# Gates of the last four graphs as three and one, layer 3 as a pair and two lone graphs, and another order of loading and masking

### Which function is being tuned?

```python
# layer 0: attention
s = ((x @ W) @ x.T) * adj
x = norm(x + softmax(where(mask, s, -1e30)) @ x)
# layer 1: graph convolution
x = norm(x + adj @ (x @ weight) + bias)
# layer 2: convolution along the nodes, message passing, gates
h = relu(bn1(conv1(x.T)))                 # one tap
x_conv = relu(bn2(conv2(h)) + x.T).T      # 17 taps
A = exp(-dist(s)) ; s = x @ w_se.T + b_se
x_nmp = A @ relu(x @ w_msg.T + b_msg)
r, z = sigmoid(gi_r + gh_r), sigmoid(gi_z + gh_z)   # gi from x_conv, x_nmp; gh from x
x = norm(x + (1 - z) * tanh(gi_n + r * gh_n) + z * x)
# layer 3: normalised adjacency
x = norm(x + relu((d[:, None] * adj * d[None, :]) @ (x @ W.T + b)))   # d = degree ** -0.5
```

### What was edited?

- Loading: `w0` is first in SyncE's queue, and `XT`, `ADJ`, `X`, `ADJT` of the first group come one by one, with other loads between them. ScalarE's queue keeps the first group's mask row and `rows_in`.
- Masks: only the first group's mask is spread by a matmul. The other three come by a DMA that broadcasts the row to 128 partitions, and GpSimd turns them into `mask_add`.
- Last group: gates of graphs 12 to 14 and of graph 15; from the transposes of y on, 12 and 13 as a pair and 14 and 15 alone. Before, both were two pairs.
- `root_norm` is split in `root` (the power) and `shift_mean`, and what VectorE normalises itself has no `shift_mean`.
- The lists of all five engines are reordered.

```diff
-BACK = [(0, 4), (4, 8), (8, 12), (12, 14), (14, 16)]
+BACK = [(0, 4), (4, 8), (8, 12), (12, 15), (15, 16)]
+THIRD = [(0, 4), (4, 8), (8, 12), (12, 14), (14, 15), (15, 16)]
...
+            def load_mask(g):
+                sp.dma_start(mask_ints(g), mask_d[:, g * W:(g + 1) * W].broadcast_to((P, W))).then_inc(s_masks_in[g], 16)
...
-            load_part(0, XT, ADJ)
-            load_part(0, X, X)
-            load_part(0, ADJT, ADJT)
+            sp.dma_start(w0[:, :], w0_d).then_inc(s_w0, 16)
+            load_part(XT)
+            load_part(ADJ)
             sp.dma_start(matrices[:, 0:4 * P], matrices_d[:, 0:4 * P]).then_inc(s_matrices, 16)
+            load_part(X)
             sp.dma_start(staging[:, 0:U_IH_CONV * P], conv_d).then_inc(s_conv_w, 16)
+            load_part(ADJT)
...
-            interp(0, 2); interp(2, 4); scores(0, 2); spread_mask(0); scores(2, 4); spread_mask(1); turn_prob(0, 2)
-            spread_mask(2); attend(0, 2); turn_prob(2, 4); spread_rows(); attend(2, 4); spread_mask(3); aggregate(0, 2)
...
-            pass_messages(3); weigh3(8, 12); gates_x(12, 14); gates_nmp(12, 14); aggregate3(8, 12); gates_conv(12, 14)
-            gates_x(14, 16); gates_nmp(14, 16); gates_conv(14, 16); turn_y(12, 14); weigh3(12, 14); turn_y(14, 16)
-            weigh3(14, 16); aggregate3(12, 14); aggregate3(14, 16)
+            spread_mask(); interp(0, 2); interp(2, 4); scores(0, 2); scores(2, 4); spread_rows(); turn_prob(0, 2)
+            attend(0, 2); turn_prob(2, 4); attend(2, 4); aggregate(0, 2); aggregate(2, 4); weigh1(0, 2); weigh1(2, 4)
...
+            turn_v(3); taps(3, 16, 20); weigh3(8, 12); distance(3); taps(3, 20, 26); aggregate3(8, 12); pass_messages(3)
+            gates_x(12, 15); gates_nmp(12, 15); gates_conv(12, 15); gates_x(15, 16); gates_nmp(15, 16)
+            gates_conv(15, 16); turn_y(12, 14); turn_y(14, 15); weigh3(12, 14); weigh3(14, 15); turn_y(15, 16)
+            weigh3(15, 16); aggregate3(12, 14); aggregate3(14, 15); aggregate3(15, 16)
...
+            def expand_mask(g):
+
+                pool.wait_ge(s_masks_in[g], 16)
+                pool.tensor_scalar(mask_add[:, g * W:(g + 1) * W], mask_ints(g), 0, MASKED, ALU.is_equal, ALU.mult).then_inc(s_mask_far, 1)
```

More of the change, by code:

```diff
@@ L68, in mid, with third @@
     return max(0, -(-q // Q))
+def third(q):
+    return sum(a < q for a, _ in THIRD)
 def back(q):
@@ L170, in four_gnn_layers @@
         lin3_d = sb("lin3_d", [W])
+        mask_row = lin3_d[0:1, :].bitcast(I32)
         res3 = sb("res3", [W])
@@ L202, in turn_bank, with mask_ints @@
         def turn_bank(a):
-            return ps_1 if a == LAST[0] else ps_3
+            return {14: ps_r, 15: ps_1}.get(a, ps_3)
         def bank3(a):
-            return ps_0 if a == LAST[0] else ps_n if a >= GRAPHS - Q else ps_3
-        def mask_bank(g):
-            return (ps_2, ps_h, ps_n, ps_z)[g]
+            return {12: ps_n, 14: ps_z, 15: ps_0}.get(a, ps_3)
+        def mask_ints(g):
+            return mask_add[:, g * W:(g + 1) * W].bitcast(I32)
         def earlier(bank_of, pieces, a):
@@ L220, in four_gnn_layers @@
         s_in = [sem(f"s_in{g}") for g in range(GROUPS)]
-        s_first_scores, s_first_x, s_first_adjt = sem("s_first_scores"), sem("s_first_x"), sem("s_first_adjt")
-        s_first = {XT: s_first_scores, ADJ: s_first_scores, X: s_first_x, ADJT: s_first_adjt}
+        s_first = {kind: sem(f"s_first_{name}") for kind, name in ((X, "x"), (XT, "xt"), (ADJ, "adj"), (ADJT, "adjt"))}
         s_mask_in, s_rows_in, s_w_se = sem("s_mask_in"), sem("s_rows_in"), sem("s_w_se")
+        s_masks_in = [sem(f"s_masks_in{g}") for g in range(GROUPS)]
+        s_mask_far = sem("s_mask_far")
         s_one_row, s_mask_bits, s_maskps, s_rowsps = sem("s_one_row"), sem("s_mask_bits"), sem("s_maskps"), sem("s_rowsps")
@@ L277, in pieces_to, with by_vector, shifts_to @@
         def pieces_to(i, q):
-            return front(q) if i < 2 else back(q)
+            return front(q) if i < 2 else third(q)
+        def by_vector(i, a):
+            return a < Q if i < 2 else i == 3 and a == GRAPHS - 1
+        def shifts_to(i, q):
+            pieces = FRONT if i < 2 else THIRD
+            return sum(a < q and not by_vector(i, a) for a, _ in pieces)
         def slot(i, q):
@@ L351, in _, with load_part @@
         def _(sp):
-            def load_part(g, first, last):
-                sp.dma_start(inputs[:, g, first:last + 1, :].rearrange("p k c -> p (k c)"),
-                             inputs_d[g * P:(g + 1) * P, first * W:(last + 1) * W]).then_inc(s_first[last], 16)
+            def load_part(kind):
+                sp.dma_start(inputs[:, 0, kind, :], inputs_d[0:P, kind * W:(kind + 1) * W]).then_inc(s_first[kind], 16)
+            def load_mask(g):
+                sp.dma_start(mask_ints(g), mask_d[:, g * W:(g + 1) * W].broadcast_to((P, W))).then_inc(s_masks_in[g], 16)
             def load(g):
                 sp.dma_start(inputs[:, g, :, :].rearrange("p k c -> p (k c)"), inputs_d[g * P:(g + 1) * P, :]).then_inc(s_in[g], 16)
-            load_part(0, XT, ADJ)
-            load_part(0, X, X)
-            load_part(0, ADJT, ADJT)
+            sp.dma_start(w0[:, :], w0_d).then_inc(s_w0, 16)
+            load_part(XT)
+            load_part(ADJ)
             sp.dma_start(matrices[:, 0:4 * P], matrices_d[:, 0:4 * P]).then_inc(s_matrices, 16)
+            load_part(X)
             sp.dma_start(staging[:, 0:U_IH_CONV * P], conv_d).then_inc(s_conv_w, 16)
+            load_part(ADJT)
+            sp.dma_start(vecs[:, :], vecs_d).then_inc(s_vecs, 16)
             sp.dma_start(matrices[:, 4 * P:4 * P + SE], matrices_d[:, 4 * P:4 * P + SE]).then_inc(s_w_se, 16)
             load(1)
+            load_mask(1)
             sp.dma_start(staging[:, U_IH_CONV * P:U_SUM * P], gates_d).then_inc(s_gates_w, 16)
             load(2)
-            sp.wait_ge(s_mask_bits, 1)
+            load_mask(2)
             load(3)
-            for a, b in BACK:
+            load_mask(3)
+            for a, b in THIRD:
                 g = a // Q
-                sp.wait_ge(*((s_x4_last, b - a) if (a, b) == LAST else (s_x4, b)))
+                sp.wait_ge(*((s_x4_last, 1) if by_vector(3, a) else (s_x4, b)))
                 sp.nop(nofuse=True)
                 sp.dma_start(out_d[g * P:(g + 1) * P, cols(a, b)], x4[:, cols(a, b)]).then_inc(s_store, 16)
-            sp.wait_ge(s_store, 16 * len(BACK))
+            sp.wait_ge(s_store, 16 * len(THIRD))
         @block.tensor
@@ L387, in split_product, with spread_mask @@
                 return pe.matmul(ps, wl, hi, start=False, stop=stop)
[L389 to L394, removed]
+            def spread_mask():
+                pe.wait_ge(s_one_row, 1)
+                pe.wait_ge(s_mask_bits, 1)
+                pe.matmul(ps_2[:, :], one_row[:, :], mask_bits, start=True, stop=True).then_inc(s_maskps, 1)
             def spread_rows():
@@ L400, in spread_rows @@
                 pe.wait_ge(s_mask, 1)
-                pe.matmul(mask_bank(0)[:, 0:3 * P + SE], one_row[:, :].bitcast(F32), rows_in[:, :], start=True, stop=True).then_inc(s_rowsps, 1)
+                pe.matmul(ps_2[:, 0:3 * P + SE], one_row[:, :].bitcast(F32), rows_in[:, :], start=True, stop=True).then_inc(s_rowsps, 1)
             def interp(a, b):
@@ L597, in turn_y @@
                 pe.wait_ge(s_y, back(b))
-                if a == LAST[0]:
+                if a >= GRAPHS - 2:
                     pe.wait_ge(s_gr, back(b))
                 else:
-                    free(pe, s_relu3, back(earlier(turn_bank, BACK, a)))
+                    free(pe, s_relu3, third(earlier(turn_bank, THIRD, a)))
                 for q in range(a, b):
@@ new lines, in _ @@
+            interp(4, 8); scores(4, 8); centred_weights(); turn_prob(4, 8); turn_x2(0); attend(4, 8); interp(8, 12)
+            conv1(0); scores(8, 12); message(0); taps(0, 0, 4); taps(0, 4, 6); taps(0, 6, 10); turn_prob(8, 12)
+            taps(0, 10, 16); turn_v(0); aggregate(4, 8); attend(8, 12); weigh1(4, 8); distance(0); taps(0, 16, 26)
+            pass_messages(0); gates_x(0, 4); interp(12, 16); aggregate(8, 12); turn_x2(1); gates_nmp(0, 4); conv1(1)
+            gates_conv(0, 4); weigh1(8, 12); scores(12, 16); message(1); taps(1, 0, 2); taps(1, 2, 4); taps(1, 4, 12)
@@ new lines, in _ @@
+            turn_prob(12, 16); turn_v(1); turn_y(0, 4); taps(1, 12, 18); attend(12, 16); distance(1); taps(1, 18, 22)
+            taps(1, 22, 26); pass_messages(1); gates_x(4, 8); turn_x2(2); gates_nmp(4, 8); gates_conv(4, 8); conv1(2)
+            weigh3(0, 4); aggregate(12, 16); message(2); aggregate3(0, 4); taps(2, 0, 6); taps(2, 6, 10); turn_v(2)
+            turn_y(4, 8); weigh1(12, 16); distance(2); taps(2, 10, 12); taps(2, 12, 16); taps(2, 16, 20)
+            pass_messages(2); gates_x(8, 12); turn_x2(3); weigh3(4, 8); taps(2, 20, 26); aggregate3(4, 8); conv1(3)
@@ L662, in high_parts, with take_mask @@
                 act.copy(units(w_hi, i), units(staging, i)).then_inc(s_whi, 1)
```

(81 more changed lines are left out.)

108 lines of the change are left out of this document (22 added, 86 removed).

### What did one profiled run look like?

One profiled execution on the slowest core, in us unless ns is written; L12 is line 12 of the kernel. 1 busy time (PEld: TensorE's weight loads), 2 busy tenths in 40 slices (PEclk: granted clock), 3 DMA queues, 4 the chain that ended last, 5 costly groups with the idle time before them and its releaser, 6 DMA issues.

```text
span 150.5 us, 2704 instructions; the slowest of 8 cores (147.8 to 150.5 us)
## 1 busy us (share of the span) xinstructions
PE 124.6 (83%) x805; PEld 108.4 (72%) x805; DVE 90.8 (60%) x330; ACT 81.4 (54%) x189; POOL 79.2 (53%) x161
## 2 busy tenths in 40 slices
PE   0097949779999999999999999999999999982510
PEld 0064528436998998899997889998889999971400
DVE  0124353898798934578787059737449686597561
ACT  3015661249795498854367980633968075851702
POOL 7005029712899870695067648266082876235422
PEclk9999999999999999999999999999999999999555
DMA  2999993000000000000000000000000100100102
GB/s 55 197 302 307 326 360 131 2 0 0 7 2 0 4 0 0 0 0 7 0 0 0 0 0 4 0 2 0 0 7 8 64 0 4 68 2 0 72 0 70
DMA packets 2466, 7.52 MB, mean 50 GB/s; under 512 B 530, under 2 KB 915, under 8 KB 1939
## 3 DMA queue, kind: packets, MB, share of 16 engines
q1 hardware_dynamic: 2160, 7.28, 15.3%
q10 hardware_dynamic: 292, 0.08, 0.3%
HBM read 6.31 MB, written 1.05 MB: 49 GB/s over the span
## 4 chain that ended last, share of the span: by engine, by line
PE 69%; issue 10%; POOL 7%; DMA 5%; DVE 4%; ACT 2%; DVEq 0%; POOLq 0%; ACTq 0%
PE ps_n L385 6%; PE ps_n L387 6%; PE ps_n L386 6%; DMA w<-in_w 5%; PE ps_r L385 4%; PE ps_r L386 4%; PE ps_r L387 4%; POOL rstd L1171 4%; PE ps L445 3%; PE ps L452 2%; PE ps L513 2%; PE ps L434 2%; PE ps L616 2%; PE ps_h L385 1%; PE ps_z L387 1%
## 5 line engine op out<-in xcount | busy, mean ns | idle before, releaser
L1171 POOL TENSOR_TENSOR rstd<-var,half 128x4 f32<-128x4 f32 (+1 forms) x20 | 17.9, 895 | 23.7 <-DVE var L867 15.7
L792 ACT ACTIVATE x<-res,shift,rstd 128x128 f32<-128x128 f32 x38 | 15.8, 491 | 10.3 <-POOL shift L1177 10.3
L385 PE MATMUL ps_n<-h_hi,w_hi 128*128 128x256 f32 x72 | 21.1, 293 | 0.3 <-issue 0.3
L387 PE MATMUL ps_n<-h_hi,w_lo 128*128 128x256 f32 x72 | 20.5, 285 | 0.0
L386 PE MATMUL ps_n<-h_lo,w_hi 128*128 128x256 f32 x72 | 20.5, 285 | 0.0
L385 PEld LDWEIGHTS ps_n<-h_hi,w_hi 128*128 128x128 f32 x72 | 13.6, 189 | 1.0 <-issue 1.0
L386 PEld LDWEIGHTS ps_n<-h_lo,w_hi 128*128 128x128 f32 x72 | 13.6, 189 | 0.1
L387 PEld LDWEIGHTS ps_n<-h_hi,w_lo 128*128 128x128 f32 x72 | 13.6, 189 | 0.0
L852 DVE BATCH_NORM_STATS2 stats<-res 128x6 f32<-128x128 f32 x48 | 10.7, 281 | 0.4
L1199 POOL TENSOR_TENSOR h_lo<-h,h_hi 128x512 fp32r<-128x512 f32 x3 | 4.2, 1397 | 11.9 <-ACT h_hi L726 11.9
L385 PE MATMUL ps_r<-h_hi,w_hi 128*128 128x264 f32 x32 | 9.7, 302 | 0.0
(11 more groups left out here) (267 smaller groups left out, 400.4 us busy)
## 6 DMA issues: line engine op xcount, KB each, us to landing
inputs<-in_inputs SPq DMA_DIRECT2D x3, 1024.0 KB, 17.4
staging<-in_conv SPq DMA_DIRECT2D x1, 1152.0 KB, 12.5
out<-x SPq DMA_DIRECT2D x3, 256.0 KB, 2.0
staging<-in_gates SPq DMA_DIRECT2D x1, 576.0 KB, 14.9
inputs<-in_inputs SPq DMA_DIRECT2D x1, 512.0 KB, 6.7
inputs<-in_inputs SPq DMA_DIRECT2D x2, 256.0 KB, 8.6
matrices<-in_matrices SPq DMA_DIRECT2D x1, 256.0 KB, 8.9
out<-x SPq DMA_DIRECT2D x2, 128.0 KB, 1.8
```

The lines of the kernel that those rows point to most:

```text
L385: pe.matmul(ps, wh, hi, start=start, stop=False)
L387: return pe.matmul(ps, wl, hi, start=False, stop=stop)
L792: act.activation((col2 if i == 0 else col)(out, q), (col2 if i < 2 else col)(src, q), ACT.Identity, bias=shift[i][:, j:j + 1], scale=rstd[ ...
L1171: pool.tensor_tensor(rstd[i][:, c], var[i][:, c], half[:, 0:b - a], ALU.pow).then_inc(s_rstd[i], 1)
```

### How fast was the old version?

| | |
|---|---|
| time, median of 3 | 152.59 us (152.45 to 152.66) |
| the profiled execution | 152.34 us; its slowest core spans 150.5 us |
| TensorE matmul busy | 124.6 us, 83% |
| VectorE, ScalarE, GpSimd busy | 90.8, 81.4, 79.2 us |
| first matmul starts at | 7.63 us |
| DMA | 7.52 MB |

### What was predicted before the run?

It took w0's arrival and a chain of short steps to bound the start, TensorE 62 to 126 us, a chain through all engines the end. 152.6 - 3.3 (start) + 1.1 (end) = 150.4 us, range 147.9 to 152.9.

### What happened to the run time?

Run time went up by 1.0%.

The changed kernel took 154.07 us (153.83 to 154.10, 4 runs) beside 152.52 us for the kernel before on the same chip: ratio 1.0103, with a 95% interval of 1.0079 to 1.0127. It is slower, by about 1.6 us. The slowest core spans 152.3 us instead of 150.5.

What follows compares the result with a forecast made beforehand.

Steps and rivals of the forecast that it cites:

- Of these 4.2 us I let 3.3 reach the end: Start: w0 about 2 us earlier plus 2.2 us from three mask spreads leaving TensorE; 3.3 us of it kept.
- the full middle: 62 to 126 us: TensorE busy 63.48 of 64 us, so the start's win is kept if split weights are ready.
- one of its two terms: Start: first matmul about 2 us earlier with w0 leading the queue; the other term is 2.2 us from mask spreads.
- neither of the two prices: Last gates, lone graph's 27 products: 0.06 us each, 1.6 us in all, or 0.22 us each, 5.9 us; about half each.
- Three graphs go at 0.17 us as estimated: Last gates: products of three graphs at about 0.17 us make 4.7 us, 1.4 later than the first pair.
- the 1.1 us in the sum: End: split gates and two more powers against shorter vector steps cost 0 to 3 us, 1.1 in the middle.
- The sentence on the strongest way to slower: Lone graph's products at f32 pace, gates ending 4 us later, start's gain 2.5 us or less: about 153.7 us; slower 0.14.
- Its second condition: Start's gain held up by the weight splits to 2.5 us or less.

### Why was the prediction wrong?

The forecast was 150.4 us with a range up to 152.9 and 80% on faster. The time is 154.07, 1% slower than the kernel before (152.52 us on the same chip).

**The main cause: the opening gave back its lead.** Up to the first aggregation of layer 1 the changed kernel is 2.8 us ahead on the median core (18.87 us instead of 21.66). From there to the first gates it needs 4.0 us more for the same work (33.69 us plus 1.75 us of moved work, against 31.47). The traces and runs show three parts of this and of what follows:

- VectorE starts the layer 1 norms of the first group 9.9 us after that aggregation begins instead of 6.4 (medians). Two things stand in front of them: GpSimd's first mask expansion of 1.95 us, ahead of the powers that the norms need, and the logits of graphs 4 to 7 on VectorE itself. Take one away and the other still holds them. With the old order of the calls and the expansions kept, the norms start 9.3 us after it and the kernel takes 154.00 us; with the expansions left out and the new order kept they start 10.0 us after it.
- TensorE, which waits longer, then has its granted clock at the half level for 3.4 us on five cores and for 6.8 us on three (30.6 to 37.4 us on the slowest, where the attend of four graphs takes 2.04 us and not 1.05). The three longer falls go with 1.0 us more to the first gates. With matmuls whose result nobody reads put in TensorE's waits, cores without the fall needed 32.0 us and cores with 3.4 us of it 33.3.
- The third expansion pushes a GpSimd addition beside a VectorE operation that TensorE waits for, which then takes 1.78 us instead of 0.69. With the expansions left out this is gone on every core, and the stretch between the first and the last gates is 1.2 us shorter (73.21 us instead of 74.39).

The ratio to the kernel before is 1.0103 for the changed kernel, 1.0016 and 1.0031 with two sets of unread matmuls, 0.9986 without the expansions (the masks of 12 of 16 graphs left out), and 0.9875, or 150.07 us, with the larger set of matmuls and without the expansions. Together the two edits take back 2.4 of the 4.0 us lost in the opening and the 1.2 us behind it.

**The step that failed: "Of these 4.2 us I let 3.3 reach the end".** The prediction took it that what the start wins is kept, from the full middle, where TensorE is busy 63.5 of 64 us. That was true of the middle: the stretch between the first and the last gates takes 71.7 us for equal work, as before. But a lead at 20 us has to get through the stretch from 20 to 50 us first, and there several engines take turns. The three expansions were named as a reason to keep 3.3 and not 4.2 us, without a price, while the list put one straight in front of the powers that layer 1 waits for. The new order in that stretch and the clock were not in the sum at all. In place of 3.3 us kept, the lead of 2.8 us was followed by a loss of 4.0.

**The start: one of its two terms did not come.** 2 us were expected from w0 (64 KB) at the head of the queue, and 2.2 us from three mask spreads fewer on TensorE. w0 did land in 2.2 us instead of 6.9, but the first product of the graphs then waited 2.9 us for the inputs and began at 7.36 us instead of 7.63 on the slowest core, and on the median core at 7.22 instead of 6.83. On the slowest core the queues moved about 1 MB in the first 8 us in both kernels, so the input was no earlier for being split. From the first product to the aggregation cores that ran at the half pace throughout need 13.0 us instead of 15.3, and cores with an early stretch of full clock 11.3 to 11.6 instead of 13.9. At equal clock that is 2.3 to 2.6 us less, as expected for the spreads. The early stretch is worth 1.4 us to a core that has it, and six cores had it and not two, which nothing in the sum foresaw.

**The lone graph's products: neither of the two prices.** The prediction gave half a chance each to 0.06 us and to 0.22 us per product of 128 columns. The timeline of the changed kernel shows starts 0.11 to 0.12 us apart at full clock, hardly less than at 256 columns:

```profile
134.50 0.28 PE L408 MATMUL ps<-x2T_hi,w_hi 128*128 128x128 f32 x1
134.61 0.27 PE L409 MATMUL ps<-x2T_lo,w_hi 128*128 128x128 f32 x1
134.72 0.28 PE L410 MATMUL ps<-x2T_hi,w_lo 128*128 128x128 f32 x1
```

Three graphs go at 0.17 us as estimated. The Trainium skill, page "TensorE: Matmul & The Clock Gate", section "Wait — 56ns, not 53.3ns?", gives 55.6 ns between the starts of matmuls of 128 columns at full clock; these three-product chains in fp32r do not agree, with 0.11 us, and the measurement decides. The page's figure is for back-to-back matmuls; here each product also has a weight load of its own. The gates cost 1.0 us more, and what follows them 1.5 us less, because the last piece's vector steps work on one graph. So the end brought about 0.5 us and did not cost the 1.1 us in the sum: this term was 1.6 us too high, and hid a part of the loss in the opening. With the gates in pairs again the part behind them took 16.55 us instead of 14.96, and the time did not change (ratio 1.0128).

**The sentence on the strongest way to slower named 153.7 us, close to the time, but by the wrong mechanism.** It had the gates end 4 us later by the price of narrow products. They do end 3.3 us later on the slowest core (137.4 instead of 134.0), but all except 1.0 us of it is lateness carried in from the opening and one moved aggregation. Its second condition, a gain at the start held up on the way, was the real one, but by the norms and the clock and not by the weight splits that it named. Its own terms, 4 us later and 2.5 us kept, also give 154.1 and not 153.7.

**The clock.** On the slowest core TensorE is idle for 1.1 of the 2 us before 30 us and then at the half level until 37.4 us. The Trainium skill, same page, section "What's actually happening", says that the half rate is the state of an engine at rest and that activity lifts it; the traces agree: extra matmuls whose result nobody reads made the kernel 1.1 to 1.3 us faster, and with them and without the expansions four of the eight cores had the full clock through the whole stretch. In the kernel before every core runs at the half pace until 24.9 to 28.9 us, and all take 31.5 us to the first gates: there TensorE waits for others anyway. Two of its cores show a mean granted clock of 0.914 and the others 0.96, which is no sign of a slower clock: the records of the others begin only where the clock rises, and the two had an early stretch at the full level and have the shortest spans (147.8 and 148.7 us).

What stays open: 1.6 of the 4.0 us lost in the opening are still lost with the clock up and the expansions gone, where the norms start 9.6 us after the aggregation. The new order, with the logits ahead of the norms, is the obvious suspect, but the old order without the expansions was not run. An expansion on another engine, or the masks spread as before with the rest of the change kept, was not tried either.

### What carries over to other kernels?

A gain at the start reaches the end only through every stretch that follows; where TensorE is not yet full, look at which engine the freed time meets next, and do not read it from the stretch where TensorE is. Moving a small job from a full engine to an idle one is free only if it lands in the idle time: three expansions of 1.95 us cost 1.8 us because they came when GpSimd was wanted. When two things can hold up the same step, taking away one shows nothing; take away both. Where a reordering lengthens TensorE's waits, look for a fall of the clock behind them (3.4 us at the half level cost 1.0 to 1.3 us here), and test it by putting unread matmuls into the waits.

### What did the runs show of the hardware that was not expected?

- Adding work to TensorE made the kernel faster: 1.0016 with about 4 us of unread matmuls against 1.0103 without.
- A chained product in fp32r takes 0.11 us at 128 columns and 0.12 at 256; from there it grows (0.17 at 384). Below 256 columns nothing was saved here.
- Putting a small load first in the queue made that load fast (2.2 instead of 6.9 us to landing) and the 256 KB behind it no faster; it landed just before 7.36 us.
- The half clock before 25 to 29 us cost the kernel before nothing behind the first aggregation: interp of four graphs took 1.92 us on one core and 1.02 on another, and both had their first gates 31.5 us after aggregate. In 30 to 38 us the same loss doubled the time of matmuls that others wait for. In these traces it has a price only where TensorE is the last to be ready.
- The granted clock reads 1.00 where a core has no record yet. The durations of equal matmuls (1.91 against 1.02 us) tell the level there.
- A VectorE operation on 512 columns with two inputs in SBUF took 1.78 us instead of 0.69 while GpSimd added two tensors of that size, and that addition took 1.83 us instead of 1.27.
